# Attention's row maxima and scores in 32-row array tiles, four matmuls of each per half unit, in a transformer layer with experts

## The chip, the cores and the metric

One Trainium2 chip, all 8 NeuronCores, each with its own 4 of the 32 sequences; nothing passes between cores. The metric is the device time of the slowest core in microseconds. A core has TensorE (PE) for matmuls, VectorE (DVE), ScalarE (ACT) and GpSimd (POOL) for the rest, and SyncE (SP), which here only issues transfers. Each engine works through its instructions in the written order; they wait for each other with semaphores.

## The reference

```python
xn = layernorm(x)                                    # x: 32 x 256 x 128
out = x + attention(xn) + ffn(xn)
# attention: 16 heads of 8 dimensions, rotary embedding of q and k
scores = einsum('bqhd,bkhd->bhqk', q, k) / sqrt(8)
attn   = softmax(scores, axis=-1)                    # 256 x 256 per head
a      = einsum('bhqk,bkhd->bqhd', attn, v) @ Wo.T + bo
# ffn: router picks 4 of 32 experts (2 of 4 groups first), each expert 128 -> 64 -> 128
scores = sigmoid(tokens @ router.T); sfc = scores + router_bias
hidden = silu(gate(tokens)) * up(tokens)             # all experts
mixed  = sum of the 4 chosen experts' down(hidden), weighted; plus a shared expert 128 -> 128 -> 128
```

All in float32. Softmax subtracts each row's maximum before the exponential.

## The kernel before

**Sizes.** A core has 4 sequences of 256 tokens, taken as NT = 2 halves of 512 tokens. Every expert is computed for every token, two experts to a step of 128 rows: 16 pairs and the shared one, KINDS = 17, for each half of the tokens, so MU = 34 "experts" m. Attention is cut into AU = 16 units u (sequence b, group g of four heads).

**Precision.** Matmuls of the experts take one pass over numbers rounded to the format fp32r, three times: x1·w1, x1·w2, x2·w1, where x2 and w2 are what rounding left over (`product`, L448 to L452). For attention q and k are split the same way, and the three products are stacked along the rows: 8 dimensions x 3 = 24 rows for a head. To stack them, the split q and k of 512 tokens are written to memory (`spill`, six DMAs for each half of the tokens, L340) and read back in the stacked layout (`load_q` L355, `load_k` L361).

**Maxima and scores before.** The four heads of a unit lie below each other in KS[b], 4 x 24 = 96 rows. QM holds the queries of each head in its own 24 of 96 rows, with zeros elsewhere; POOL clears half of QM (L836) and a DMA of 1,536 KB copies the zeros to the other half (L400). A step s of `maxima` takes one head: two matmuls of 96 rows and 256 columns (L519) into one bank, and DVE takes the row maxima (L984). After four heads PE turns the 8 columns of maxima (`turn_max`, L554), ACT negates them into NM (L686) and sends them by a DMA into a 97th row of QM (L703); KS has ones in its 97th row. A step k of `scores` is then one matmul of 97 rows and 512 columns (L532), two heads against half of the keys, with the maximum already subtracted. ACT takes the exponential into PT (L712). `values` (L548) multiplies with V in 32-column tiles, four heads side by side; a column of ones in V gives the sums. ACT copies the result out (`keep_out`, L719), PE turns it (`turn_out`, L560), DVE divides (L990, L993), PE turns back (L565) and multiplies with Wo (L570).

**The experts.** `gate` and `up` go to the banks GB and UB, three matmuls each. ACT takes tanh (L726), DVE forms the two products (`gated` L1014, `times_up` L1020), POOL weights with the routing weights, spread over the rows in WB (`weighted`, L829), ACT rounds (L734), POOL forms the rest (L833), and three experts later `down` adds into YB.

**What sets the order.** A hand-written program of steps s, the same numbering on every engine. Before, a step has one head's maxima, one scores matmul of eight steps ago (BACK = 8), and every second step one gate, the other one up; `values` runs in pairs every second step. So an expert takes two steps, a unit four. The second routing (the choice of experts for tokens 512 to 1023) is ten parts of small DVE instructions, one every second step from step 6. "Turns" (transposes and the product with Wo) share one bank, MB, and its users are counted by `misc_done` and `misc_used`.

**The banks of PSUM.** GB, UB, one for maxima (in the first eight steps four), two for scores, PVB for values, YB, MB.

## Time and profile before

| | |
|---|---|
| median of 3 runs | 212.19 us (209.57 to 213.38) |
| the profiled execution, slowest core (core 1), span | 209.8 us |
| spans of the 8 cores in it | 204.0 to 209.8 us |
| PE busy | 169.4 us (81%), 974 matmuls |
| DVE busy | 144.4 us (69%) |
| POOL busy | 116.1 us (55%) |
| ACT busy | 101.4 us (48%) |
| DMA | 21.90 MB, mean 104 GB/s |

Busy shares are means over stretches with different limits, so they are to be read by stretch. In rows of the timeline the first number is the start, the second the time from the first start to the last end of the merged instructions. Durations of matmuls overlap: a matmul's record lasts until its last result has left the array, while the next has long begun. What a matmul costs is therefore the distance between two starts.

### The profile page before, as it was taken

The numbers are of one execution on the slowest core, as the hardware profiler recorded it, in microseconds if no ns is written. First come the engines' busy times: TensorE is split into PE (matmuls) and PEld (weight loads), VectorE is DVE, ScalarE is ACT, GpSimd is POOL, SyncE is SP. The second block draws the span as 40 slices with busy tenths as digits, with TensorE's granted clock in tenths as the row PEclk, the third lists the DMA queues.
The fourth block names the chain that finished last, engine by engine and source line by source line (L and its number), as shares of the span: only waits on it lengthen the run. The fifth ranks groups of instructions, "written<-read, shape, count | busy, mean of one in ns | idle before, by whom it ended". The sixth has DMA issues, their size and how long they took to land.

```text
span 209.8 us, 3991 instructions; the slowest of 8 cores (204.0 to 209.8 us)
## 1 busy us (share of the span) xinstructions
PE 169.4 (81%) x974; PEld 124.2 (59%) x974; DVE 144.4 (69%) x326; ACT 101.4 (48%) x202; POOL 116.1 (55%) x95
## 2 busy tenths in 40 slices
PE   0069991804969699978859999999999999999993
PEld 0067980703958366745637776676677667766642
DVE  3567999602497988899995566766676766772542
ACT  0056660310024636733734766566657467457561
POOL 8233493542066667853967694465566556647600
PEclk9999997665596969999988999999999999999997
DMA  3882822413793329379150304313241431421001
GB/s 99 214 320 82 245 64 99 159 64 88 170 179 86 96 100 248 125 233 195 48 138 4 101 13 105 94 32 93 64 100 54 102 76 29 103 75 27 5 0 50
DMA packets 14166, 21.90 MB, mean 104 GB/s; under 512 B 1568, under 2 KB 6944, under 8 KB 14048
## 3 DMA queue, kind: packets, MB, share of 16 engines
q1 hardware_dynamic: 13072, 20.96, 36.7%
q10 hardware_dynamic: 1072, 0.69, 1.3%
q8 instruction: 9, 0.15, 0.3%
q14 instruction: 13, 0.11, 0.2%
HBM read 16.19 MB, written 3.80 MB: 95 GB/s over the span
## 4 chain that ended last, share of the span: by engine, by line
PE 61%; DVE 12%; DMA 11%; issue 8%; SPq 4%; ACT 1%; POOL 1%; DVEq 0%; ACTq 0%; POOLq 0%
PE bank L450 11%; PE bank L451 10%; PE bank L452 10%; PE bank L519 10%; PE bank L548 7%; DMA spill<-qk 6%; PE bank L532 6%; SPq L340 4%; DMA x_all<-x 3%; DVE MX L984 3%; DMA QM<-spill 2%; PE bank L560 1%; DVE chain L1014 1%; PE bank L446 1%; PE bank L570 1%
## 5 line engine op out<-in xcount | busy, mean ns | idle before, releaser
L829 POOL TENSOR_TENSOR chain<-chain,WB 128x512 f32<-128x512 f32 x31 | 40.0, 1290 | 47.6 <-DVE chain L1020 38.1
L984 DVE TENSOR_REDUCE MX<-bank 128x2 f32<-128x512 f32 x64 | 43.8, 687 | 24.0 <-PE bank L519 23.6
L712 ACT ACTIVATE PT<-bank 128x512 f32<-128x512 f32 x64 | 38.1, 595 | 26.1 <-PE bank L532 26.1
L519 PE MATMUL bank<-KS,QM 96*128 96x256 f32 x128 | 30.8, 327 | 19.1 <-DVE MX L984 10.1
L519 PEld LDWEIGHTS bank<-KS,QM 96*128 96x128 f32 x128 | 24.0, 211 | 34.2 <-issue 31.0
L833 POOL TENSOR_TENSOR h<-chain,h 128x512 fp32r<-128x512 f32 x32 | 41.3, 1290 | 2.3 <-ACT h L734 2.3
L1014 DVE SCALAR_TENSOR_TENSOR chain<-chain,bank 128x512 f32<-128x512 f32 x34 | 23.2, 683 | 21.0 <-ACT chain L726 21.0
L726 ACT ACTIVATE chain<-bank 128x512 f32<-128x512 f32 x34 | 20.3, 598 | 27.6 <-PE bank L452 27.3
L450 PE MATMUL bank<-xs,wm 128*128 128x512 f32 x68 | 28.6, 421 | 4.9 <-DVE chain L1014 4.9
L451 PE MATMUL bank<-xs,wm 128*128 128x512 f32 x68 | 27.9, 410 | 0.0
L452 PE MATMUL bank<-xs,wm 128*128 128x512 f32 x68 | 27.8, 410 | 0.0
L532 PE MATMUL bank<-QM,KS 97*128 97x512 f32 x64 | 26.0, 406 | 0.0
L1020 DVE SCALAR_TENSOR_TENSOR chain<-chain,bank 128x512 f32<-128x512 f32 x34 | 23.2, 683 | 3.1 <-PE bank L452 2.4
L446 PE MATMUL bank<-tab 128*128 128x128 f32 x76 | 13.5, 352 | 10.8 <-DMA tab<-table 10.8
L734 ACT ACTIVATE h<-chain 128x512 fp32r<-128x512 f32 x34 | 21.2, 623 | 0.0
L548 PE MATMUL bank<-PT,V 128*32 128x256 f32 x256 | 20.4, 391 | 0.0
L446 PEld LDWEIGHTS bank<-tab 128*128 128x128 f32 x76 | 13.3, 265 | 11.1 <-issue 10.7
L450 PEld LDWEIGHTS bank<-xs,wm 128*128 128x128 f32 x68 | 13.5, 198 | 6.7 <-issue 6.6
L808 POOL TENSOR_TENSOR wm<-stage,wm 128x384 fp32r<-128x384 f32 x12 | 12.1, 1012 | 8.4 <-ACT wm L657 8.2
L450 PE MATMUL bank<-h,wm 128*128 128x512 f32 x34 | 15.8, 466 | 0.2 <-DVE h L1035 0.2
L452 PEld LDWEIGHTS bank<-xs,wm 128*128 128x128 f32 x68 | 13.5, 198 | 3.2
L532 PEld LDWEIGHTS bank<-QM,KS 97*128 97x128 f32 x64 | 12.4, 194 | 3.3 <-issue 0.4
(111 smaller groups left out, 247.3 us busy)
## 6 DMA issues: line engine op xcount, KB each, us to landing
WB<-wide SPq DMA_DIRECT2D x32, 256.0 KB, 4.3
spill<-qk SPq DMA_DIRECT2D x12, 256.0 KB
stage<-moe_w SPq DMA_DIRECT2D x2, 1152.0 KB, 11.8
QM<-QM SPq DMA_DIRECT2D x1, 1536.0 KB, 10.8
KS<-spill SPq DMA_DIRECT2D x4, 384.0 KB, 9.3
QM<-spill SPq DMA_DIRECT2D x16, 96.0 KB
WB<-moe_w SPq DMA_DIRECT2D x1, 960.0 KB, 13.2
y<-x_all SPq DMA_DIRECT2D x4, 128.0 KB, 1.9
```

Of the source, the lines that this page charges most:

```text
L446: pe.matmul(MB[:, 0:P], ident, ident, start=True, stop=True)
L450: pe.matmul(out, w1, x1, start=start, stop=False)
L451: pe.matmul(out, w2, x1, start=False, stop=False)
L452: return pe.matmul(out, w1, x2, start=False, stop=stop)
L519: last = pe.matmul(bank_of_max(s)[:, q * L:(q + 1) * L], QM[0:STACK, u % QM_SLOTS, h, q * P:(q + 1) * P], KS[b][0:STACK, g, :], start=True ...
L532: pe.matmul(SB[k % 2][:, :], KS[b][0:LMROW + 1, g, kb * P:(kb + 1) * P], QM[0:LMROW + 1, u % QM_SLOTS, 2 * hp:2 * hp + 2, :].rearrange("p ...
L548: last = pe.matmul(PVB[32 * j:32 * j + 32, (g % 2) * L:(g % 2 + 1) * L], V[:, b * QB + kb, GH * g + j, :], PT[:, k % 4, e * L:(e + 1) * L] ...
L712: act.activation(PT[:, k % 4, :], SB[k % 2][:, :], ACT.Exp, scale=1.0 / float(np.sqrt(np.float32(HD)))).then_inc(p_done, 1)
L829: pool.tensor_tensor(chain[:, m % CHAIN, :], chain[:, m % CHAIN, :], WB[:, w % WIDE_SLOTS, r % 2, :], ALU.mult).then_inc(c_done, 1)
L833: pool.tensor_tensor(h2[:, m % 2, :], chain[:, m % CHAIN, :], raw(h1[:, m % 2, :]), ALU.subtract).then_inc(h2_done, 1)
L984: v.tensor_reduce(MX[:, u % 2, h, :], bank_of_max(s)[:, :].rearrange("p (q c) -> p q c", q=QB), AX.X, ALU.max).then_inc(mx_used, 1)
L1014: v.scalar_tensor_tensor(ch, ch, 1.0, GB[:, :], ALU.add, ALU.mult).then_inc(a_done, 1)
```

## The change

Step numbers now count half units of attention: step s handles pair `s % 2` (two heads) of unit `s // 2`, one whole expert (gate and up), and the scores of three steps ago (LAG = 3); `values` runs once for each unit, four steps after it (VLAG = 4).

- A head's 24 rows of q and k start at 32 h (h = 0 to 3), so a matmul takes one 32-row strip of the array. QS holds the queries without zeros between; QM, its copy DMA and the DMAs of ones go. POOL clears QS and sets all of KS to one. The load of K is four DMAs of 24 rows instead of one of 96.
- `attention(s)`: four maxima matmuls (two heads, two blocks of 128 queries; the heads to different banks), then four score matmuls of 256 columns. Each group has its own wait ahead of its first matmul.
- DVE takes the maxima of two banks in one reduce of 1,024 columns, into columns 24, 56, 88 and 120 of an otherwise zero MX. PE turns MX with two full transposes, so that each head's maxima come out in the 25th row of its strip, and DVE subtracts the whole from QS (`shift_queries`). The 25th row of KS is ones. ACT's `negate` and its 16 DMAs go.
- ACT takes one exponential over two banks (1,024 columns) instead of two over one.
- MB, the bank of the turns, is now the first of the two maxima banks. A turn waits for this step's reduce, and the next maxima wait for the reader of each earlier turn.

```diff
@@ turns, steps
-BACK = 8
-PVLAG = 2
-FIRST_HALVES = {-3: 0, -2: 1, -1: 2, 2: 3}
-PAUSE = 6
+LAG = 3
+VLAG = 4
+FIRST_HALVES = {-2: 0, -1: 1}
+PAUSE = 3
-WARM_STEPS = {4: 6, 8: 6}
+WARM_STEPS = {0: 6, 1: 6, 2: 6}
-ROUTE_STEP = 6
+ROUTE_STEP = 3
@@ banks
-        GB, UB, MXB, SB, PVB, YB, MB = bank[0], bank[1], bank[2], bank[3:5], bank[5], bank[6], bank[7]
-        bank_of_max = lambda s: bank[2 + s % 4] if s < BACK else MXB
+        psum = stack.enter_context(nc.psum_tensor("psum", [P, 8, T], F32))
+        bank = [psum[:, n, :] for n in range(8)]
+        GB, UB, MXB, SB, PVB, YB, MB = bank[0], bank[1], bank[2:4], bank[4:6], bank[6], bank[7], bank[2]
@@ SP
-            sp.wait_ge(qm_clear, 1)
-            sp.dma_start(raw(QM[0:STACK, GROUPS:QM_SLOTS]), raw(QM[0:STACK, 0:GROUPS])).then_inc(qm_copied, 16)
@@ PE
+            def turn(use, emit, s):
...
+                wait(pe, mx_used, min(s + 1, HALVES))
                 wait(pe, misc_used, misc[use])
                 emit(use[1]).then_inc(misc_done, 1)
...
+            def attention(s):
+                n = s - LAG
+                if 0 <= s < HALVES:
...
+                    wait(pe, mx_used, s)
+                    wait(pe, misc_used, max([misc[use] + 1 for use in misc if step_of[use] < s], default=0))
+                if 0 <= s < HALVES:
+                    for block in range(2):
+                        for e in range(2):
+                            r = QUAD * (2 * pair + e)
+                            last = pe.matmul(MXB[e][:, block * L:(block + 1) * L], QS[r:r + ROWS, u, block * P:(block + 1) * P],
+                                             KS[r:r + ROWS, b, g, :], start=True, stop=True)
+                    last.then_inc(mx_done, 1)
+                if 0 <= n < HALVES:
...
+                    pe.wait_ge(misc_used, misc["max", nu] + 1)
+                    wait(pe, p_done, n)
+                    for block in range(2):
+                        for e in range(2):
+                            r = QUAD * (2 * npair + e)
+                            last = pe.matmul(SB[e][:, block * L:(block + 1) * L], KS[r:r + ROWS + 1, nb, ng, block * P:(block + 1) * P],
+                                             QS[r:r + ROWS + 1, nu, :], start=True, stop=True)
+                    last.then_inc(s_done, 1)
...
             def turn_max(u):
-                pe.wait_ge(mx_used, 4 * (u + 1))
-                return pe.transpose(MB[0:GH * QB, 0:P], MX[:, u % 2].rearrange("p h q -> p (h q)"), ident)
+                pe.wait_ge(mx_used, 2 * (u + 1))
+                for q in range(QB):
+                    last = pe.transpose(MB[:, q * P:(q + 1) * P], MX[:, q, :], ident)
+                return last
@@ PE, a step
+                attention(s)
+                if 0 <= m < MU:
+                    gate(m)
...
+                if 0 <= m - DOWN_LAG < MU:
+                    down(m - DOWN_LAG)
+                uses = turns_at(s)
+                for use in uses[:1]:
+                    turn(use, TURNS[use[0]], s)
+                if 0 <= m < MU:
+                    up(m)
+                for use in uses[1:]:
+                    turn(use, TURNS[use[0]], s)
+                u, r = divmod(s - VLAG, 2)
+                if r == 0 and 0 <= u < AU:
+                    values(u)
@@ ACT
-                act.activation(PT[:, k % 4, :], SB[k % 2][:, :], ACT.Exp,
+                act.activation(PT[:, 2 * pair:2 * pair + 2, :], psum[:, 4:6, :], ACT.Exp,
@@ DVE
+                columns = MX[:, :, :].rearrange("p q (h r) -> p h q r", r=QUAD)
+                v.tensor_reduce(columns[:, 2 * pair:2 * pair + 2, :, ROWS], psum[:, 2:4, :].rearrange("p e (q c) -> p e q c", q=QB),
+                                AX.X, ALU.max).then_inc(mx_used, 1)
+            def shift_queries(u):
+                v.wait_ge(misc_done, misc["max", u] + 1)
+                v.tensor_tensor(QS[:, u, :], raw(QS[:, u, :]), MB[:, 0:L], ALU.subtract).then_inc(misc_used, 1)
```

On PE, in the middle of the program (experts with all of attention beside them), the rows before read as follows: L519 are maxima, L532 scores, L548 `values`, L450 to L452 an expert's product, L554 a turn of maxima.

```order
L519 MATMUL bank<-KS,QM 128x256 [waits mx_used]
L519 MATMUL bank<-KS,QM 128x256
L450 MATMUL bank<-xs,wm 128x512 [waits a_done]
L451 MATMUL bank<-xs,wm 128x512
L452 MATMUL bank<-xs,wm 128x512
L532 MATMUL bank<-QM,KS 128x512 [waits m_in1,p_done]
L554 MATMUL bank<-tab,MX 8x128 [waits misc_used,mx_used]
L450 MATMUL bank<-h,wm 128x512 [waits h2_done]
```

And now, in the same region, L505 being maxima, L516 scores, L537 the turn of maxima, L427 to L429 an expert's product:

```order
L505 MATMUL psum<-KS,QS 128x256 [waits mx_used,misc_used]
L505 MATMUL psum<-KS,QS 128x256 x3
L516 MATMUL psum<-QS,KS 128x256 [waits misc_used,p_done]
L516 MATMUL psum<-QS,KS 128x256 x3
L427 MATMUL psum<-xs,wm 128x512 [waits a_done,w2_done]
L428 MATMUL psum<-xs,wm 128x512
L429 MATMUL psum<-xs,wm 128x512
L427 MATMUL psum<-h,wm 128x512 [waits h2_done]
L428 MATMUL psum<-h,wm 128x512
L429 MATMUL psum<-h,wm 128x512
L537 MATMUL psum<-tab,MX 128x128 [waits mx_used,misc_used]
L537 MATMUL psum<-tab,MX 128x128
```

Maxima and scores now stand together ahead of the gate, where an expert's product lay between them; the maxima also wait for the reader of the last turn, and `up` comes only behind the turn.

On DVE, same region, before (L984 a reduce of one head, L1014 `gated`, L1020 `times_up`):

```order
L984 TENSOR_REDUCE MX<-bank 128x2 [waits mx_done,misc_done]
L1014 SCALAR_TENSOR_TENSOR chain<-chain,bank 128x512 [waits t_done]
L984 TENSOR_REDUCE MX<-bank 128x2 [waits mx_done]
L1020 SCALAR_TENSOR_TENSOR chain<-chain,bank 128x512 [waits u_done,a_done]
L984 TENSOR_REDUCE MX<-bank 128x2 [waits mx_done]
```

and now (L949 a reduce of two heads, L954 `shift_queries`, L984 `gated`, L990 `times_up`):

```order
L949 TENSOR_REDUCE MX<-psum 128x2x2 [waits mx_done]
L954 TENSOR_TENSOR QS<-QS,psum 128x256 [waits misc_done]
L984 SCALAR_TENSOR_TENSOR chain<-chain,psum 128x512 [waits t_done]
L990 SCALAR_TENSOR_TENSOR chain<-chain,psum 128x512 [waits u_done,a_done]
L949 TENSOR_REDUCE MX<-psum 128x2x2 [waits mx_done]
```

Every second reduce is followed by the shift, which waits for PE's turn of what that reduce wrote; in the routing stretch a part of the routing stands between the shift and `gated`.

On SP, the loads around the third chunk of expert weights (L321), now:

```order
L321 DMA stage<-moe_w 128x3x768 [waits w2_done]
L343 DMA KS<-spill 24x4x256 [waits spilled2,ks_ones]
L343 DMA KS<-spill 24x4x256 x3
L343 DMA KS<-spill 24x4x256 [waits spilled2,ks_ones]
L343 DMA KS<-spill 24x4x256 x3
L362 DMA WB<-wide 64x2x512 [waits c_done]
```

Before, the two loads of KS (one DMA each) stood ahead of the chunk, and the spread into WB directly behind it.

## Rows read from the trace of the kernel before

**Rows 1.** Busy time by stretch: length, busy us (instructions) by engine, clock, DMA share, GB/s.

```profile
0.00:61.35 61.35, 34.76 (x171) 30.25 (x171) 37.97 (x118) 18.09 (x34) 27.75 (x23) 0.83 0.53 148
61.35:111.65 50.30, 40.73 (x216) 28.94 (x217) 44.81 (x105) 25.30 (x53) 32.99 (x28) 0.90 0.51 137
111.65:197.70 86.05, 85.98 (x537) 60.64 (x536) 56.58 (x95) 53.18 (x108) 54.67 (x45) 1.00 0.26 65
197.70:209.80 12.10, 7.95 (x54) 4.35 (x52) 5.03 (x9) 4.87 (x9) 0.64 (x1) 0.91 0.07 22
```

**Rows 2.** Timeline, PE alone, 165 to 169 us: start, length, line, tiles, count.

```profile
165.76 0.48 PE L450 MATMUL bank<-h,wm 128*128 128x512 f32 x1
...
166.54 0.40 PE L519 MATMUL bank<-KS,QM 96*128 96x256 f32 x2
...
166.78 0.40 PE L450 MATMUL bank<-xs,wm 128*128 128x512 f32 x1
...
167.48 0.40 PE L532 MATMUL bank<-QM,KS 97*128 97x512 f32 x1
...
167.81 0.64 PE L548 MATMUL bank<-PT,V 128*32 128x256 f32 x8
...
168.38 0.50 PE L519 MATMUL bank<-KS,QM 96*128 96x256 f32 x2
...
168.72 0.40 PE L450 MATMUL bank<-xs,wm 128*128 128x512 f32 x1
```

**Rows 3.** Timeline, all engines, 151 to 152.3 us (PEld: weight loads).

```profile
151.09 0.16 PEld L548 LDWEIGHTS bank<-PT,V 128*32 128x32 f32 x8 [0.17 <-issue]
...
151.66 0.50 PE L519 MATMUL bank<-KS,QM 96*128 96x256 f32 x2
...
151.89 0.19 PEld L450 LDWEIGHTS bank<-xs,wm 128*128 128x128 f32 x1
...
152.01 0.19 PEld L451 LDWEIGHTS bank<-xs,wm 128*128 128x128 f32 x1
...
152.27 0.69 DVE L984 TENSOR_REDUCE MX<-bank 128x2 f32<-128x512 f32 x1 [0.70 <-PE bank L519]
```

**Rows 4.** Page, costliest groups: busy us, mean ns | idle before, releaser.

```profile
L984 DVE TENSOR_REDUCE MX<-bank 128x2 f32<-128x512 f32 x64 | 43.8, 687 | 24.0 <-PE bank L519 23.6
```

**Rows 5.** Waits, 61.3 to 111.6 us: total us, times, longest.

```profile
DVE MX L984 <- PE bank L519: 2.4, 8, 0.5
```

**Rows 6.** Timeline of SP, 0 to 130 us: start and length of issuing.

```profile
19.09 0.52 SPq L400 DMA_DIRECT2D QM<-QM  x1
...
24.74 8.73 SPq L340 DMA_DIRECT2D spill<-qk  x6
...
66.16 9.57 SPq L340 DMA_DIRECT2D spill<-qk  x6
...
88.95 7.45 SPq L380 DMA_DIRECT2D WB<-wide  x4
```

**Rows 7.** Timeline, all engines, 49 to 60 us.

```profile
49.38 1.57 PE L519 MATMUL bank<-KS,QM 96*128 96x256 f32 x4 [8.30 <-DMA QM<-spill]
...
51.61 0.76 PE L519 MATMUL bank<-KS,QM 96*128 96x256 f32 x2 [0.66 <-DMA QM<-spill]
...
53.88 2.76 PE L446 MATMUL bank<-tab 128*128 128x128 f32 x12
...
58.98 1.20 DVE L946 TENSOR_SCALAR sc<-sc 128x64 f32<-128x64 f32 x1
```

**Rows 8.** Timeline, all engines, 197 to 210 us.

```profile
197.70 0.69 DVE L1014 SCALAR_TENSOR_TENSOR chain<-chain,bank 128x512 f32<-128x512 f32 x1 [1.54 <-ACT chain L726]
...
204.35 0.26 DVE L990 RECIPROCAL rs<-bank 128x16 f32<-128x16 f32 x1 [1.65 <-PE bank L560]
...
206.16 0.69 DVE L1006 TENSOR_TENSOR x_all<-bank,x_all 128x512 f32<-128x512 f32 x1 [1.15 <-ACT OTn L686]
...
207.07 0.42 DVE L1009 TENSOR_TENSOR x_all<-bank,x_all 128x256 f32<-128x256 f32 x1 [0.22 <-PE bank L570]
```

323 lines of the change are left out of this document (133 added, 190 removed).

## The prediction

> **What bounds the kernel now.** I read the busy table by stretches first, cutting the span where DVE starts `gated` (the first product with a gate result, L1014) of expert 2, 12 and 33 [rows 1, 8]. There are 34 experts (17 for each half of the tokens). Four stretches follow, with different limits. Up to 61.35 the kernel waits for transfers and start-up chains. From 61.35 to 111.65 DVE works on the second routing between everything else: 44.8 of 50.3 us busy, 10 experts, 5.03 us each. From 111.65 to 197.70 PE is busy 85.98 of 86.05 us at the full clock, 21 experts, 4.10 us each: here alone PE time is end time. The last 12.10 us are a tail. So the same saving on PE is worth much in the third stretch and little in the second, where the reader should look at DVE.
>
> In the PE-bound stretch the timeline gives prices as distances between starts, since the durations overlap [rows 2]: a 512-column expert matmul 0.233 us (three from 166.78 to 167.48), a maxima group (two of 256 columns) 0.24 us (166.54 to 166.78), a score matmul 0.23 us, a `down` of three matmuls 0.78 us. Going over to the 32-column tiles of `values` costs 0.10 us (167.48 to 167.81, less 0.23), and the eight records of one `values` pair take 0.57 us until the next group starts; the maxima group behind it takes 0.34 instead of 0.24. Summed for two experts: 12 gate and up matmuls 2.80, two downs 1.56, four maxima groups 1.16 (two of them dearer by 0.10), four scores 0.92, `values` twice 1.34, turns about 0.45; 8.2 us, which is the 2 x 4.10 found.
>
> **The change, part by part.**
>
> *Attention's matmuls.* Counts of columns stay: 128 maxima matmuls of 256 columns, and the scores go from 64 of 512 to 128 of 256. New is that two neighbours lie in different 32-row strips and different banks. What the trace has nearest is `values`: its column tiles start together, all eight weight loads within 0.16 us [rows 3]. I take the same for a pair of row tiles: one pair per 0.12 us, so 0.48 us for maxima and scores of a half unit. Below lies 0.36 (the scores lie in the strips that the maxima leave free, so they may overlap too); above lies no overlap, 8 x 0.12 = 0.96. The value taken is nearest to the `values` rows. Per two experts maxima and scores cost 0.96 where they cost 2.08. Against that stand one more change of tiling (five instead of four, +0.10) and two transposes of 0.11 for the maxima where one was (+0.11). `values` runs once per unit with 16 records instead of twice with eight, which saves one change: -0.10.
>
> The row that speaks against this is that 128-column loads follow each other no closer than 0.12 us (151.89 and 152.01) [rows 3], though those were in the full array. By the Trainium skill, "TensorE: Matmul & The Clock Gate", section "LDWEIGHTS (loading the stationary operand)", a load costs its columns over 1.2 GHz whatever its rows, about 107 ns here; eight in a row would take 0.86 us and leave no gain, and the section on packing small matmuls says that loads into other row groups do overlap. Only the row-tiled kernel's trace can decide; it is rival B. The 0.10 us for a change of tiling agrees with the drain in "TensorEngine Tiling (Array Packing)", section "Key Properties".
>
> *The shared bank.* Before, the turns had a bank of their own. Now MB is the first maxima bank. So a turn waits for this step's reduce, and the next maxima wait for the reader of the turn. I lay out two half units with the prices above; a reduce of 1,024 columns is put at 1.22 us: 0.69 for 512 [rows 4] and twice the 0.27 by which DVE's 512 columns (0.69) exceed its 256 (0.42) [rows 8]; back to back each takes 0.09 less, the reduce starts 0.39 us after the last maxima matmul (0.50 group and 0.11 us more) [rows 3], 128x256 from PSUM is 0.42 on DVE [rows 8], a signal 0.10. Odd half unit from 0: gate 0.57 to 1.27, down to 2.03 (with the tables above 0.76), reduce 0.51 to 1.73, so the maxima's turn starts at 2.03 without a wait, shift 2.54 to 2.96, `up` to 2.95, next half unit at 3.06. Even half unit: `times_up` holds DVE to 4.07, reduce to 5.29, so the turn, ready at 5.12, waits to 5.39: a stall of 0.27. Then a turn of 0.44 or 0.22, `up` 0.70, `values` 0.09 + 1.03: the pair ends at 7.65 or 7.43. Four experts take 15.08 us, 3.77 each. Over 21: -0.33 x 21 = -6.9 us. Two turns lie behind `up` with nothing to cover their readers (the maxima's turn in step 15, y in step 23), about 1.0 us each: +2.1. Half of the possible second overlap, about -1.2. Sum of this stretch **-6** (bounds -9 to +2).
>
> *The routing stretch.* DVE's 44.8 us [rows 1] contain 20 reduces, 0.60 from one start to the next operation's = 12.0; now 10 at 1.13 = 11.3. Added are 5 shifts at 0.35 to 0.42 (+1.9), each behind a round trip from the reduce over PE and back, 0.10 + 0.11 + 0.39 = 0.6 us, in which DVE, being in order, does nothing: +3. In exchange DVE's waits for the maxima go, 2.4 us over eight waits [rows 5], by perhaps half, and the separate wait for twice as many groups. Sum **+2** (-1 to +5). ACT loses the 16 negations with their DMAs and 32 of 64 exponentials' fixed cost; it was at half load (25.3 of 50.3 us) [rows 1], so that is worth nothing here.
>
> *The start.* The 1,536 KB copy of zeros into QM goes. It kept DMA busy from 19 to 27, and the spill issued at 24.74 had to follow it [rows 1, 6]; the second spill, with no such copy ahead, still took 9.57 us to issue against 8.73, so I expect 1.5 us (0 to 3) and not the copy's whole length. The first maxima now need all four heads' rows: before, the first started at 49.38 and the fourth head's at 51.61 [rows 6, 7], so the new start is 51.6 - 1.5 = 50.1. From there routing 1 could start on DVE 9.6 us later (58.98). Now: reduce 0 ends at 2.1, but 12 warm records of 0.21 (2.56 us at the low clock: 2.76 for twelve, less the last one's end [rows 7]) hold PE to 3.1; reduce 1 ends at 5.2, its turn and shift at 6.4; the next warm 12 hold PE to 8.3 (7.0 at the full clock), reduce 2 ends at 10.5, reduce 3 at 12.7, the shift at 14.1 (11.8 at the full clock). Take 13: 63.1 instead of 59.0, **+4** (+2 to +6.5). Where four banks of maxima ran ahead before, one pair now waits for its own reduce, and no cover is there.
>
> *The queue of SP.* Loads of K are four DMAs instead of one, and eight K loads stand behind the experts' third chunk and ahead of the spread that left at 88.95 [rows 6]: about 0.7 us each, 6 us later than now. Its rows are needed two to three experts later, 10 to 15 us, so zero; rival C is that it isn't.
>
> *The tail.* The last `values` now stand in step 34 instead of four half steps after the last gate, so `turn_out` no longer stands behind the last `down`, with DVE's division 6.65 us after the last gate product (204.35, 197.70) [rows 8]: **-1.5** (-0.5 to -2.5).
>
> Sum: +4 + 2 - 6 - 1.5 = **-1.5 us** on the profiled 209.8. The three runs have the median 212.19, 2.4 above this execution; I carry the difference over: 210.7, say **210.5 us**.
>
> **The rivals.** *A, faster: the overlap pays in full and DVE is not stretched.* For it speaks that DVE's busy time leaves 5.5 us of the routing stretch free [rows 1]. Start +2, routing 0, PE stretch -8, tail -2.5: 203.7 us. *B, slower: loads of row tiles follow one another.* The same layout with a block of 0.96 gives 4.08 us per expert, so the PE stretch turns from -6 to +1.7 (only the two uncovered turns are left): +6.2, 218.4 us. It decides from a block of about 0.8 us. For it speaks the 0.12 us between loads, against it the 0.16 us for eight loads of `values` [rows 3]. *C, the WB rows come late.* Weighting on POOL stands until they land; up to 3 us, 211 to 213.5, within 2%. *D, slower: the shared bank is dearer than 0.27 us for two experts.* If DVE comes to its reduce later than laid out, each 0.1 us per expert costs 3.1 us over 31 experts; above 0.19 us per expert the kernel is slower by 2%. At 0.3 it is 219.8 us. Against it: DVE is busy only 56.6 of 86.05 us in that stretch [rows 1].
>
> **How the numbers follow.** Forecast 0.40 (206.5 to 214.5), A 0.25, B 0.15, C 0.10, D 0.10. About 2%, 4.2 us, is what a measurement of this kernel can tell from no change. Faster: A and a tenth of the forecast, 0.30; slower: B, D and the forecast's upper end, 0.27; the rest 0.43. The range leaves out the far half of A and the greater part of B and D: 203.0 to 217.5.
>
> **What the changed profile would show.** The first gate product of expert 2 near 65 (start), expert 12 near 117 (routing), expert 33 near 197, and 10.6 us of tail. Of a maxima and score block: from its first matmul to the gate's first 0.57 us if pairs overlap, above 1.0 by B. On DVE, a reduce of 1.2 us and a shift 0.8 us behind its end. On PE, idle time released by the reduce in even half units, 0.27 us each; if that is 1 us, D. PE below the full clock in the PE-bound stretch would make all of this wrong, as would a reduce much longer than 1.22.

## The result

| | median | range | runs |
|---|---|---|---|
| before | 212.19 us | 209.57 to 213.38 | 5 |
| after | 219.73 us | 218.77 to 220.81 | 5 |

The ratio is 1.041 (95% interval 1.033 to 1.049): the changed kernel is slower by 4%, 7.5 us. Forecast were 210.5 us (range 203.0 to 217.5), so a time within 2% of before; 219.7 is above the range. In some executions the cores of one die run slower at a lower granted clock; the ratios leave such executions out, and rows come from cores that are not in that state.

**The profile after.** The page of the changed kernel, slowest core (core 4, 219.3 us): busy times, the chain of work that ended last by engine, and the groups of the new reduce and of the shift.

```profile
PE 167.6 (76%) x1066; PEld 113.9 (52%) x1066; DVE 143.7 (66%) x310; ACT 98.2 (45%) x154; POOL 119.3 (54%) x96
...
PE 43%; DVE 18%; DMA 14%; issue 14%; SPq 5%; ACT 3%; POOL 1%; DVEq 1%; ACTq 0%; POOLq 0%
...
L949 DVE TENSOR_REDUCE MX<-psum 128x4 f32<-128x1024 f32 x32 | 39.1, 1223 | 21.7 <-PE psum L505 21.7
...
L954 DVE TENSOR_TENSOR QS<-QS,psum 128x256 fp32r<-128x256 f32 x16 | 6.7, 421 | 16.3 <-PE psum L537 16.3
```

PE is busy for a smaller share (76%, before 81%), though it has 1,066 matmuls instead of 974. In the chain PE's share fell from 61% to 43% and DVE's rose from 12% to 18%; 14% is "issue", time in which the engine waited for nothing that the page can name, where it was 8% before. The reduce has the forecast length (1,223 ns against 1.22), and 32 of them take 39.1 us where 64 took 43.8 [rows 4]. The shift's 16.3 us of idle time before it, 1.02 us each, released by PE's turn L537, is new.

Busy time of the same core by stretch. The cuts stand where DVE starts `gated` (now L984) of expert 2, 12 and 33, as in [rows 1]; same columns.

```profile
0.00:67.08 67.08, 36.80 (x198) 30.31 (x198) 39.15 (x118) 18.84 (x34) 31.17 (x24) 0.88 0.42 116
67.08:116.76 49.68, 40.77 (x264) 26.10 (x260) 41.99 (x102) 26.39 (x41) 33.22 (x28) 0.89 0.49 141
116.76:204.60 87.84, 81.68 (x568) 52.17 (x567) 57.24 (x83) 50.07 (x75) 53.09 (x44) 0.98 0.23 59
204.60:219.30 14.70, 8.32 (x45) 5.32 (x43) 5.27 (x10) 2.91 (x5) 1.78 (x2) 0.71 0.07 19
```

| stretch | before, core 1 | after, core 4 | change | forecast | change of the median over 8 cores |
|---|---|---|---|---|---|
| start, to expert 2 | 61.35 | 67.08 | +5.7 | +4 | +6.5 |
| routing, 2 to 12 | 50.30 | 49.68 | -0.6 | +2 | -0.2 |
| PE-bound, 12 to 33 | 86.05 | 87.84 | +1.8 | -6 | +0.8 |
| tail | 12.10 | 14.70 | +2.6 | -1.5 | +1.7 |
| span | 209.8 | 219.3 | +9.5 | -1.5 | +9.9 |

(The last column takes the same cuts on every core of the two profiled executions; medians of parts need not add up to that of the span. The slowest cores' spans differ by 2 us more than the medians of the runs do.) The expected gain of the PE-bound stretch isn't there at all: PE has less to do (81.68 us busy in 87.84) and stands for 6 us, where it stood for 0.07 before.

**A typical pair of half units**, timeline of the same core, all engines (start, length, engine, line; in brackets the idle time before and what ended it). L505 maxima, L516 scores, L427 to L429 an expert's product, L537 the turn of maxima, L544 `turn_out`, L949 reduce, L954 shift.

```profile
175.80 0.39 PE L505 MATMUL psum<-KS,QS 24*128 24x256 f32 x2
...
175.81 0.39 PE L516 MATMUL psum<-QS,KS 25*128 25x256 f32 x2
...
176.41 1.23 DVE L949 TENSOR_REDUCE MX<-psum 128x4 f32<-128x1024 f32 x1 [0.68 <-PE psum L505]
...
177.51 0.40 PE L429 MATMUL psum<-h,wm 128*128 128x512 f32 x1
...
178.00 0.41 PE L537 MATMUL psum<-tab,MX 128*128 128x128 f32 x2
...
178.51 0.42 DVE L954 TENSOR_TENSOR QS<-QS,psum 128x256 fp32r<-128x256 f32 x1 [0.88 <-PE psum L537]
...
179.08 0.50 PE L505 MATMUL psum<-KS,QS 24*128 24x256 f32 x4
...
179.40 0.50 PE L516 MATMUL psum<-QS,KS 25*128 25x256 f32 x4
...
179.84 0.50 PE L427 MATMUL psum<-xs,wm 128*128 128x512 f32 x1
...
180.24 1.22 DVE L949 TENSOR_REDUCE MX<-psum 128x4 f32<-128x1024 f32 x1
...
181.82 0.63 PE L544 MATMUL psum<-tab,OT 128*128 128x128 f32 x4 [0.32 <-DVE MX L949]
...
184.07 0.39 PE L505 MATMUL psum<-KS,QS 24*128 24x256 f32 x2
```

First the good part. Where nothing held them (175.80), maxima and scores in different strips start 0.01 us apart, and the eight are done in 0.44 us (175.80 to the gate at 176.25 in the same timeline): the overlap is there, rival B is out. The Trainium skill, "TensorE: Matmul & The Clock Gate", section "The mechanism" (Part 3, on packing small matmuls), says that a weight load overlaps with matmuls under way if it goes to another row group (strip). The trace agrees: the first loads of the maxima and of the scores start at 175.80 and 175.81 us, beside the matmuls.

Then the losses. *Odd half unit* (175.80 to 179.08, 3.28 us; laid out 3.06). The reduce ends at 177.64, the last `down` matmul started at 177.51 and makes room at 177.74. The turn starts at 178.00, 0.36 us behind the reduce's end; I had put 0.10. (The reduce also started 0.61 us behind the first maxima where 0.51 was laid out: the last maxima matmuls start 0.22 us behind the first, not 0.12, as the scores run beside them.) *Even half unit* (179.08 to 184.07, 4.99; laid out 4.59). The shift comes between and holds `gated` (from 178.85) and `times_up` (179.64 to 180.33 in the same timeline), the reduce follows at once and ends at 181.46, and the turn starts at 181.82, again 0.36 us later. PE had been ready since 181.33 (its last `down` matmul started at 181.10). The block behind the shift also takes longer: maxima at 179.08, scores only at 179.40, gate at 179.84, so 0.76 us instead of 0.44 (0.66 in most even half units, with 0.23 between maxima and scores). Two half units take 8.27 us (8.21 to 8.27 around here, 7.95 to 8.5 in most of the stretch) where 7.54 were laid out and 8.2 were found before. That is 0.7 us for two experts, 7.4 us for 10.5 such pairs.

Two other things are in the stretch of this core. The two half units with an uncovered turn, for which 1.0 us each was added, took 4.92 and 5.28 us, 1.6 and 2.0 more than other odd ones. And behind the second of them the clock fell:

```profile
161.62 0.50 PE L505 MATMUL psum<-KS,QS 24*128 24x256 f32 x4 [1.26 <-DVE x_all L979]
...
163.59 0.63 PE L428 MATMUL psum<-h,wm 128*128 128x512 f32 x1
```

PE stood for 1.26 us for the reader of the turn of y, the experts' sum, and from about 163 to 166 a matmul took 0.63 us instead of 0.39 (granted clock 0.50 from 164 to 166 us, that is 1.2 GHz). Cores 4 and 7 have such a spell here and take 87.8 us for the stretch, the other six, without it, 86.0 to 86.3. Core 0 had the same wait (1.25 us) and kept its clock. So 1.5 of the 7.8 us that the stretch of core 4 missed by are this spell; by the medians of the cores the stretch missed by 6.8 us.

**The start**, same timeline:

```profile
50.90 0.80 PE L505 MATMUL psum<-KS,QS 24*128 24x256 f32 x4 [5.80 <-DMA QS<-spill]
...
51.63 2.93 PE L423 MATMUL psum<-tab 128*128 128x128 f32 x12
...
54.49 0.79 PE L505 MATMUL psum<-KS,QS 24*128 24x256 f32 x4
55.39 1.23 DVE L949 TENSOR_REDUCE MX<-psum 128x4 f32<-128x1024 f32 x1 [2.36 <-PE psum L505]
...
56.98 0.66 PE L537 MATMUL psum<-tab,MX 128*128 128x128 f32 x2 [1.70 <-DVE MX L949]
...
60.13 0.70 PE L505 MATMUL psum<-KS,QS 24*128 24x256 f32 x4
...
65.72 1.12 DVE L912 TENSOR_SCALAR sc<-sc 128x64 f32<-128x64 f32 x2
```

First maxima at 50.90 (forecast 50.1), the second group 3.6 us later (forecast 3.1), since the warm matmuls (L423) stand in between, the turn again 0.36 behind the reduce's end (55.39 + 1.23 = 56.62), the third group 9.2 us behind the first (8.3). Routing starts at 65.72, before at 58.98 [rows 7].

**The routing stretch**, same timeline (L795 POOL's `weighted`, L901 a small routing operation):

```profile
92.84 1.28 POOL L795 TENSOR_TENSOR chain<-chain,WB 128x512 f32<-128x512 f32 x1 [2.68 <-DMA WB<-wide]
...
93.15 1.06 DVE L901 TENSOR_TENSOR above<-sfc,t 128x64 f32<-128x64 f32 x1
...
95.69 0.20 DVE L901 TENSOR_TENSOR above<-sfc,t 128x64 f32<-128x64 f32 x1
```

The same DVE instruction takes 1.06 us while POOL works (it ends 0.1 us behind POOL's instruction) and 0.20 us while POOL stands. The 63 small operations of the routing took 21.4 us in this stretch before and take 16.2 now (medians over the cores), with the same shapes.

**The tail**, same timeline:

```profile
209.52 0.26 DVE L960 RECIPROCAL rs<-psum 128x16 f32<-128x16 f32 x1 [1.62 <-PE psum L544]
...
210.09 0.68 DVE L1005 TENSOR_TENSOR h<-chain,h 128x512 fp32r<-128x512 f32 x1
...
210.92 0.77 PE L427 MATMUL psum<-h,wm 128*128 128x512 f32 x1 [1.51 <-DVE h L1005]
...
211.49 0.63 PE L428 MATMUL psum<-h,wm 128*128 128x512 f32 x1
...
213.69 1.19 PE L554 MATMUL psum<-woT,OTn 128*128 128x128 f32 x4 [0.72 <-ACT OTn L667]
```

The division did come earlier: 4.92 us behind the last gate product (204.60 to 209.52), before 6.65 [rows 8]. But the last rounding of DVE (L1005 at 210.09), which the last `down` (210.92) needs, now stands in DVE's queue behind this division, which waits for `turn_out`; PE stood for 1.51 us and then ran at the low clock of 1.2 GHz (0.63 us for the matmul at 211.49, which takes 0.39 at the full 2.4 GHz; the mean granted clock of this stretch is 0.71, before 0.91).

### The profile page after: what moved, and what is told of

The parts are those of the page before. It is cut to its first block, busy times and chain, and to the rows that moved or that the text cites. A ratio compares the mean times of both kernels' runs of the same rounds, so it can differ in the third digit from the quotient of the medians.

```text
span 219.3 us, 3952 instructions; the slowest of 8 cores (213.6 to 219.3 us)
## 1 busy us (share of the span) xinstructions
PE 167.6 (76%) x1066; PEld 113.9 (52%) x1066; DVE 143.7 (66%) x310; ACT 98.2 (45%) x154; POOL 119.3 (54%) x96
## 4 chain that ended last, share of the span: by engine, by line
PE 43%; DVE 18%; DMA 14%; issue 14%; SPq 5%; ACT 3%; POOL 1%; DVEq 1%; ACTq 0%; POOLq 0%
PE psum L427 9%; DVE MX L949 8%; DMA woT<-wo_w 7%; PE psum L429 7%; PE psum L428 7%; DMA spill<-qk 6%; PE psum L530 6%; DVE chain L984 4%; PE psum L505 4%; PE psum L537 3%; PE psum L423 2%; PE psum L544 2%; SPq L321 1%; DMA QS<-spill 1%; SPq L327 1%
## 5 line engine op out<-in xcount | busy, mean ns | idle before, releaser
L795 POOL TENSOR_TENSOR chain<-chain,WB 128x512 f32<-128x512 f32 x31 | 39.8, 1285 | 55.9 <-DVE chain L990 39.5
L684 ACT ACTIVATE PT<-psum 128x1024 f32<-128x1024 f32 x32 | 32.8, 1025 | 50.9 <-PE psum L516 50.9
L949 DVE TENSOR_REDUCE MX<-psum 128x4 f32<-128x1024 f32 x32 | 39.1, 1223 | 21.7 <-PE psum L505 21.7
L427 PE MATMUL psum<-xs,wm 128*128 128x512 f32 x68 | 34.3, 504 | 13.7 <-DVE chain L984 12.3
L429 PE MATMUL psum<-xs,wm 128*128 128x512 f32 x68 | 28.2, 415 | 0.0
L428 PE MATMUL psum<-xs,wm 128*128 128x512 f32 x68 | 28.2, 415 | 0.0
L990 DVE SCALAR_TENSOR_TENSOR chain<-chain,psum 128x512 f32<-128x512 f32 x34 | 23.4, 687 | 7.3 <-PE psum L429 4.5
L706 ACT ACTIVATE h<-chain 128x512 fp32r<-128x512 f32 x34 | 21.4, 629 | 13.2 <-POOL chain L795 10.4
L984 DVE SCALAR_TENSOR_TENSOR chain<-chain,psum 128x512 f32<-128x512 f32 x34 | 23.1, 681 | 6.3 <-ACT chain L698 5.6
L423 PE MATMUL psum<-tab 128*128 128x128 f32 x88 | 16.0, 356 | 12.7 <-DMA tab<-table 12.7
L505 PE MATMUL psum<-KS,QS 24*128 24x256 f32 x128 | 17.1, 345 | 9.3 <-DMA QS<-spill 5.8
L427 PEld LDWEIGHTS psum<-xs,wm 128*128 128x128 f32 x68 | 13.6, 201 | 20.1 <-issue 16.4
L698 ACT ACTIVATE chain<-psum 128x512 f32<-128x512 f32 x34 | 20.2, 595 | 6.3 <-PE psum L429 6.2
L423 PEld LDWEIGHTS psum<-tab 128*128 128x128 f32 x88 | 15.5, 268 | 13.2 <-issue 12.9
L505 PEld LDWEIGHTS psum<-KS,QS 24*128 24x128 f32 x128 | 10.6, 198 | 21.1 <-issue 21.1
L530 PE MATMUL psum<-PT,V 128*32 128x256 f32 x256 | 17.6, 394 | 0.0
L954 DVE TENSOR_TENSOR QS<-QS,psum 128x256 fp32r<-128x256 f32 x16 | 6.7, 421 | 16.3 <-PE psum L537 16.3
L427 PE MATMUL psum<-h,wm 128*128 128x512 f32 x34 | 14.7, 434 | 2.1 <-DVE h L1005 2.1
L516 PE MATMUL psum<-QS,KS 25*128 25x256 f32 x128 | 16.3, 329 | 0.0
L429 PEld LDWEIGHTS psum<-xs,wm 128*128 128x128 f32 x68 | 13.6, 200 | 3.3
```

The costliest lines, as they stand in the source:

```text
L423: pe.matmul(YB[:, 0:P], ident, ident, start=True, stop=True)
L427: pe.matmul(out, w1, x1, start=start, stop=False)
L428: pe.matmul(out, w2, x1, start=False, stop=False)
L429: return pe.matmul(out, w1, x2, start=False, stop=stop)
L505: last = pe.matmul(MXB[e][:, block * L:(block + 1) * L], QS[r:r + ROWS, u, block * P:(block + 1) * P], KS[r:r + ROWS, b, g, :], start=True ...
L530: last = pe.matmul(PVB[32 * j:32 * j + 32, (g % 2) * L:(g % 2 + 1) * L], V[:, b * QB + kb, GH * g + j, :], PT[:, j, kb * L:(kb + 1) * L], ...
```

## The experiments

Theory: PE's waits at the shared bank are the loss (rival D), and they are long because PE passes waits that are queued behind a blocked one one at a time (theory Q). Rivals: the row tiles themselves cost more than laid out; warm matmuls and DVE's order set the start and the tail, so that the bank matters little. All ratios are to the kernel before on the same chip (211.2 to 211.4 us). Runs were made on different chips; differences to `after` taken from the ratios are up to 1 us from those in microseconds given below.

**1. The turns in a bank of their own** (`own_bank`).

```diff
-        GB, UB, MXB, SB, PVB, YB, MB = bank[0], bank[1], bank[2:4], bank[4:6], bank[6], bank[7], bank[2]
+        GB, UB, MXB, SB, PVB, YB, MB = bank[0], bank[1], bank[2:4], bank[4:6], bank[7], bank[7], bank[6]
@@ turn
-                wait(pe, mx_used, min(s + 1, HALVES))
@@ attention
-                    wait(pe, misc_used, max([misc[use] + 1 for use in misc if step_of[use] < s], default=0))
```

The bank is gained by leaving something out: `values` and `down` share one bank, each `down` overwrites, and the division's reciprocal is an addition, so the result is not that of the reference. Number and sizes of the instructions stay.

> The turns get a bank of their own (MB), so a turn no longer waits for this step's reduce and the maxima no longer wait for the readers of turns. The bank comes from letting values and down share one, with two waits that keep them apart; the attention output and the sum over experts are therefore not those of the reference (each down overwrites, and the division by the row sums is an addition of 1 of the same shape); the number and size of the instructions stay. Theory S (the shared bank): in the stretch from the gate product of expert 12 to that of expert 33 PE loses 0.49 us in an even half unit to the reduce, and once each about 1.3 and 1 us behind y and the weights' turn; the 0.26 us in odd half units stay, since the turn of the maxima needs this reduce in any case. So 21 experts fall from 87.8 to about 79 to 81 us, and the kernel from 219.7 to 210 to 213 us. Theory W (the tiles): the gain that I forecast is eaten by changes of tiling and by weight loads behind each wait, the waits of the turns being covered; then the stretch stays above 86 us and the kernel above 218 us.

Measured: 209.62 us, ratio 0.990 (0.986 to 0.995), 4.9% below after. Its PE-bound stretch (core 4), same columns as above:

```profile
117.48:196.07 78.59, 75.36 (x568) 49.78 (x567) 56.10 (x84) 50.82 (x75) 53.21 (x43) 1.00 0.25 66
```

And its timeline, L951 being the reduce, L554 a turn for `wo`:

```profile
162.44 1.23 DVE L951 TENSOR_REDUCE MX<-psum 128x4 f32<-128x1024 f32 x1 [0.68 <-PE psum L503]
...
163.81 0.41 PE L537 MATMUL psum<-tab,MX 128*128 128x128 f32 x2
...
166.95 0.61 PE L554 MATMUL psum<-woT,OTn 128*128 128x128 f32 x4
```

The PE-bound stretch falls from 87.84 to 78.59, with the clock at 1.00: 7.5 us less than before. The shared bank, with the waits that come with it, costs 9.3 us in this stretch on the slowest cores and 7.7 us by the medians of the cores (86.3, 78.6), which leave out the spell at the low clock. Start and routing stay near `after` (65.8 and 51.7 us; about 1 us shorter each by the medians), which is why the whole gains only 1%. The turn now comes 0.14 us behind the reduce (162.44 + 1.23 = 163.67), and the turn of the even half unit (166.95) doesn't wait for the reduce (166.05 to 167.27) at all. Two half units take 7.36 us here, 7.49 over the whole stretch. So the tally of matmuls was right in sum, and rival D holds; that the tiles cost more than laid out is out.

**2. The turn of an even half unit behind `up`** (`even_behind_up`), on PE and DVE.

```diff
-                for use in uses[:1]:
+                early = uses[:1] if s % 2 or s >= HALVES else []
+                for use in early:
...
-                for use in uses[1:]:
+                for use in uses[len(early):]:
```

> In even half units (steps 0 to 31) the turn (out, back, wo) is issued behind up instead of ahead of it, with its reader on DVE behind times_up; values follows and covers the reader. Nothing else changes, all work is done. Theory S: the 0.49 us that PE waits for the reduce in 13 even half units go, 10 of them in the PE-bound stretch: 5 us less there, the kernel at 213 to 216 us. Theory W: no more than 1 us less, or more time, since the bank's reader now comes later.

Measured: 215.67 us, ratio 1.022 (1.017 to 1.027), 1.8% below after; PE-bound stretch 83.4 us (median of the cores 83.8, after 86.3). So a wait moved to a place where it doesn't bite gives back about a third of the bank's cost: 2.5 of 7.7 us by the medians, half of the 5 us that I expected in this stretch.

**3. Fewer and more waits in front of a turn** (`wait_order`, `more_waits`). In `after` a turn of maxima has three wait instructions ahead of it: reduce (mx_used), reader of the last turn (misc_used), and the reduce again. `turn_out` has as many (its third is for OT), the turns `back` and `wo` have two. `wait_order` puts the one that blocks last and leaves out repetitions; `more_waits` has the blocking one three times.

```diff
@@ wait_order: turn
-                wait(pe, mx_used, min(s + 1, HALVES))
                 wait(pe, misc_used, misc[use])
+                if use[0] == "out":
+                    pe.wait_ge(ot_done, use[1] + 1)
+                wait(pe, mx_used, min(s + 1, HALVES))
@@ turn_max, turn_out
-                pe.wait_ge(mx_used, 2 * (u + 1))
-                pe.wait_ge(ot_done, c + 1)
@@ more_waits: turn
-                wait(pe, mx_used, min(s + 1, HALVES))
+                for _ in range(3):
+                    wait(pe, mx_used, min(s + 1, HALVES))
```

> Only PE's waits ahead of a turn change: misc_used (and ot_done) first, then mx_used, and mx_used no longer twice. What is ordered stays the same. The trace of the changed kernel shows 0.36 us from the end of the reduce to the turn, where the kernel with a bank of its own shows 0.14; between them lie two more wait instructions of the turn, passed one after the other. Theory Q (each wait queued behind the released one costs PE about 0.1 us): in the PE-bound stretch 15 turns lose two such waits and 6 lose one, so 36 x 0.105 = 3.8 us less; the kernel at 215 to 217 us. Rival: 0.36 us is the price of reloading the array after a stall, whatever stands in the queue; then under 0.5 us.

> The changed kernel with mx_used waited for three times instead of once ahead of each turn; each further wait is met as soon as the first is. Theory Q: the 21 turns of the PE-bound stretch become 0.21 us dearer, 4.4 us there, and a part of as much in the routing stretch: the kernel at 224 to 226 us. Rival: a wait that is already met costs nothing, within 0.5 us of the changed kernel.

Measured: `wait_order` 214.19 us, ratio 1.019 (1.010 to 1.028), 5.5 us below after (4.6 by the ratios) and a little below the expected range; `more_waits` 227.45 us, 1.077 (1.070 to 1.083), 7.7 us above after and above its range. Nothing that is computed has changed. From the timeline of `wait_order` (core 4):

```profile
162.57 1.23 DVE L949 TENSOR_REDUCE MX<-psum 128x4 f32<-128x1024 f32 x1 [0.68 <-PE psum L507]
...
163.95 0.41 PE L538 MATMUL psum<-tab,MX 128*128 128x128 f32 x2
```

and of `more_waits` (core 0):

```profile
169.15 1.23 DVE L950 TENSOR_REDUCE MX<-psum 128x4 f32<-128x1024 f32 x1 [0.68 <-PE psum L506]
...
170.95 0.41 PE L538 MATMUL psum<-tab,MX 128*128 128x128 f32 x2 [0.30 <-issue]
```

From the reduce's end to the turn it is 0.15 us in the first (162.57 + 1.23 = 163.80, turn 163.95), 0.36 in `after`, 0.57 in the second (170.38, 170.95). In order of the waits queued behind the blocked one these are none, two and four: 0.105 us for each, and 0.15 for the first. The turns with one and three fit in between: `back` and `wo` start 0.25 us behind the reduce in `after`, and `wo` 0.46 us in `more_waits` (174.41, 174.87). The rival, a fixed price for starting again after a stall, is out. The share of "issue" in the chain does not measure this: it is 10% in `wait_order` and in `more_waits` alike. Two half units take 7.8 to 7.9, 8.2 to 8.3 and 8.65 to 8.75 us, so each 0.21 us at a turn is worth about 0.4 us there, once in the odd and once in the even half unit. Of what `more_waits` adds, 4.0 us lie in the PE-bound stretch (4.4 expected), 2.4 in the routing stretch and 1.0 in the start (medians of the cores).

**4. The scores without a wait of their own** (`one_wait`): the wait for the exponential stands ahead of the maxima's waits.

```diff
@@ attention
+                    if 0 <= n < HALVES:
+                        wait(pe, p_done, n)
                     wait(pe, mx_used, s)
                     wait(pe, misc_used, max([misc[use] + 1 for use in misc if step_of[use] < s], default=0))
...
-                    pe.wait_ge(misc_used, misc["max", nu] + 1)
-                    wait(pe, p_done, n)
+                    if s >= HALVES:
+                        pe.wait_ge(misc_used, misc["max", nu] + 1)
+                        wait(pe, p_done, n)
```

> The kernel after with one edit: the wait of the four scores (for the exponential that read their banks) stands ahead of the maxima's own waits, so that all eight matmuls of a half unit are released together. Theory R: where the maxima are held back, the scores' own waits are queued behind them and pass only after them, so the scores start 0.23 to 0.32 us behind the first maxima (179.08 and 179.40), where they start 0.01 us behind them in a half unit that nothing held (184.07 and 184.08); a block then takes 0.66 to 0.75 us to the gate instead of 0.44. With one group of waits every block should read 0.01 and about 0.44, unless the gate is held otherwise: in the half units behind the shift, `gated` ends at 179.53 and the gate, which overwrites its bank, can start some 0.15 us later, 179.68 instead of 179.84. So 0.16 us in every second half unit, 16 of them: 2.6 us, 217.1 us, ratio to the kernel before 1.028. Its rival: the group's own wait costs nothing, since the gate is held by the bank anyway: 219.7 us, ratio 1.040.

Measured: 219.63 us, ratio 1.040 (1.035 to 1.045): nothing. From its timeline (core 2; L507 maxima, L519 scores, L547 `turn_out`):

```profile
179.43 0.39 PE L507 MATMUL psum<-KS,QS 24*128 24x256 f32 x2
...
179.44 0.39 PE L519 MATMUL psum<-QS,KS 25*128 25x256 f32 x2
...
180.02 0.47 PE L427 MATMUL psum<-xs,wm 128*128 128x512 f32 x1
...
180.59 1.22 DVE L952 TENSOR_REDUCE MX<-psum 128x4 f32<-128x1024 f32 x1
...
182.16 0.63 PE L547 MATMUL psum<-tab,OT 128*128 128x128 f32 x4 [0.51 <-DVE MX L952]
```

The mechanism is as expected: the block behind the shift starts together (179.43, 179.44), and the gate comes after 0.59 us. Over the stretch it is 0.60 us in the even half units, where `after` has 0.66 in most and 0.76 in the one shown above; the odd ones, which nothing held, stay at 0.44. The time isn't gained, and my expectation failed for a reason that it had not weighed. The turn of that half unit waits for the reduce, and the reduce for DVE's order (shift, two products), not for the gate. PE is early and waits longer: "[0.51 <-DVE MX L952]" where `after` has 0.32. The PE-bound stretch stays at 86.4 us (86.3, medians).

**5. The warm matmuls** (`no_warm`): those behind the second and third maxima go.

```diff
-WARM_STEPS = {0: 6, 1: 6, 2: 6}
+WARM_STEPS = {0: 6}
```

> The twelve warm records of steps 1 and 2 are left out, those of step 0 stay. My reading of the start: the first reduces, turns and shifts stand in one chain, and warm matmuls hold PE beyond it in step 1 (51.6 to 54.5, where the reduce that the maxima wait for ends at 53.0) and in step 2 (57.4 to 60.1, where the shift ends at 58.2). Then routing 1 starts 3 to 3.5 us earlier, at about 62.5, and the kernel is at 216 to 217.5 us. The rival: the warm matmuls bring the granted clock up earlier; without them it stays low for longer, experts 2 to 4 take longer, and the kernel is at 219 us or above.

Measured: 216.91 us, ratio 1.027 (1.022 to 1.032), 2.8 us below after. The first `gated` of expert 2 stands at 62.83 on the slowest core (after 67.08; medians of the cores 62.0 and 64.6). The timeline (core 7, first maxima at 50.05) shows the second and third group of maxima 2.4 and 6.2 us behind the first, where they stood 3.6 and 9.2 behind it, now released by DVE:

```profile
52.44 0.80 PE L505 MATMUL psum<-KS,QS 24*128 24x256 f32 x4 [1.58 <-DVE MX L949]
...
56.26 0.79 PE L505 MATMUL psum<-KS,QS 24*128 24x256 f32 x4 [0.68 <-DVE QS L954]
```

The first gates run at the low clock for it (0.80 us for a record at 59.52, 0.50 for the same one in `after`), which costs less than the warm matmuls took.

**6. The kernel before without its copy of zeros** (`no_copy`): the only part of the change in it.

```diff
-            sp.dma_start(raw(QM[0:STACK, GROUPS:QM_SLOTS]), raw(QM[0:STACK, 0:GROUPS])).then_inc(qm_copied, 16)
...
-            pool.memset(raw(QM[0:STACK, 0:GROUPS]).rearrange("p u h c -> p (u h c)"), 0.0).then_inc(qm_clear, 1)
+            pool.memset(raw(QM[0:STACK, 0:QM_SLOTS]).rearrange("p u h c -> p (u h c)"), 0.0).then_inc(qm_clear, 1)
```

> The kernel before with one edit: POOL clears all eight slots of QM and the 1,536 KB copy of zeros is not issued. This is the part of the change that I put at 1.5 us. If the spill waited for the copy, the first maxima start at about 47.5 to 48 instead of 49.4, and the kernel is 1 to 2 us below the kernel before; if the spill's own pace sets its end, the difference is under 0.5 us.

Measured: 210.32 us, ratio 0.996 (0.992 to 1.000). On the slowest cores the first reduce starts at 48.42 instead of 50.25, 1.8 us (forecast 1.5); but the first maxima of the kernel before start anywhere from 45.7 to 50.1 on the eight cores, and their medians are 47.5 and 46.3, 1.2 us apart. At the end 0.9 us are left, at the edge of what can be told from none.

**7. DVE's last rounding ahead of the division** (`tail_order`).

```diff
+                if m - 2 == MU - 1:
+                    rest_h(m - 2)
...
-                    if MU - LAST_H <= m - 2 < MU:
+                    if MU - LAST_H <= m - 2 < MU - 1:
```

> On DVE the rest of the last expert (rest_h of 33) is put ahead of the last division instead of behind it. In the changed kernel the last h was rounded by 208.2 us, but its rest started at 210.1, behind the division that waits for PE's turn at 208.8; PE then stood 1.5 us and its granted clock fell. Theory: the rest starts at about 208.3, the last down 1.8 us earlier, and the tail after the last gate product is 14.7 - 2 to 3 = 12 to 12.7 us. Rival: the division and what follows it (back, wo, add, store) is the longer chain; then the tail shrinks by under 0.5 us.

Measured: 217.12 us, ratio 1.032 (1.025 to 1.040), 2.6 below after. This interval and that of `after` (1.033 to 1.049) overlap, so the whole alone would not show it; the stretch does: the tail takes 11.7 us on the slowest core (median of the cores 11.7, after 13.8). Timeline of its core 7:

```profile
207.48 0.69 DVE L1005 TENSOR_TENSOR h<-chain,h 128x512 fp32r<-128x512 f32 x1 [0.40 <-ACT h L706]
...
208.36 0.48 PE L427 MATMUL psum<-h,wm 128*128 128x512 f32 x1
...
210.63 0.68 PE L554 MATMUL psum<-woT,OTn 128*128 128x128 f32 x4 [0.72 <-ACT OTn L667]
```

The rounding starts at 207.48 instead of behind the division, the last `down` follows `turn_out` without a wait, and PE keeps its clock (0.68 us for the product with Wo, after 1.19).

**8. The edits together** (`combo`: 2, `wait_order`, 5 and 7) **and with the fourth** (`combo_one_wait`).

> All that the runs so far point to, all work done: turns of even half units behind up, waits in the new order, no warm matmuls in steps 1 and 2, the last rest ahead of the last division. If the savings add up (even turns -4, waits -2, since only odd turns now meet a late reduce, warm -2.8, tail -2) the kernel is at 208 to 210 us, under the kernel before (211 to 212). If they overlap, as the waits are then covered already, 210 to 212 us.

> The same edit on the kernel of the four edits (209.96 us). There the turns stand behind `up`, so nearly every block is held by the reader of a turn: 15 of the 18 blocks between 111.5 and 183 read 0.23 to 0.30 us from the first maxima to the first scores, and 0.66 to 0.73 us to the gate. Theory R: in the half units behind a divide the gate is not held by its bank and gains the whole 0.22 us; in those behind a shift it gains 0.06 (163.64, with `gated` ended at 163.43 and 0.15 behind it). 16 x 0.22 x 0.7 + 16 x 0.06 = 3.4 us at most: 206.6 to 208 us, ratio to the kernel before 0.978 to 0.985. Its rival, nothing gained: 210 us, ratio 0.995.

Measured: `combo` 209.96 us, ratio 0.995 (0.990 to 1.000); `combo_one_wait` 207.00 us, ratio 0.982 (0.977 to 0.987). The second does all the work of the reference and beats both kernels, the one before by 1.8%. An even half unit of it (core 7; L509 maxima, L521 scores, L552 a turn that now stands behind `up`):

```profile
142.96 0.39 PE L509 MATMUL psum<-KS,QS 24*128 24x256 f32 x2
...
142.97 0.38 PE L521 MATMUL psum<-QS,KS 25*128 25x256 f32 x2
...
143.56 0.47 PE L427 MATMUL psum<-xs,wm 128*128 128x512 f32 x1
...
145.72 0.38 PE L552 MATMUL psum<-tab,ON 128*128 128x128 f32 x2
```

The same edit that gave nothing in 4 gives 3.0 us here (207.00 against 209.96; 2.7 by the ratios), 2.2 of them in the PE-bound stretch (82.6 to 80.3, medians of the cores). Two things differ from 4, and both are in it. In the odd half units the block was not held at all in `after` (0.01 us from maxima to scores), but in `combo` it is held by the reader of the turn that now stands behind `up` (0.23 us, and 0.66 to the gate); there the edit makes the block 0.22 us shorter and the half unit 0.15 (3.22 to 3.07). In the even half units the block is 0.07 shorter (0.67 to 0.60), as it was in 4, and here it is passed on (4.47 to 4.35): the turn at 145.72 starts 0.23 us behind the matmul ahead of it, so without a wait, and nothing waits for the reduce. The even half units bear out the reading in 4; the larger part of the gain is a loss that the moved turns had brought.

## Why the prediction was wrong

By its own steps:

- *Attention's matmuls.* Right in sum: the layout without its stall gave 7.27 us for two experts (7.54 less 0.27), and with the bank of its own 7.36 was measured (7.49 over the stretch). In detail it was partly luck. Where nothing holds the block, not only pairs overlap but maxima with scores too, the lower bound of the forecast: 0.44 us to the gate, where 0.57 was laid out. Against that `gated` and `times_up` on DVE start 0.79 us apart, where 0.60 was laid out, and the reduce starts 0.10 later.
- *The shared bank.* This step failed, and its stretch is 7.8 of the 11 us (1.5 of them the spell at the low clock). The structure of the layout was right (odd: hidden, even: wait for the reduce), but the term "a signal 0.10" was mis-sized. It was 0.36 at the turns of maxima and `turn_out`, 0.15 for the signal and 0.21 for two wait instructions queued behind the blocked one, and 0.25 at the turns with one such wait. That made a wait out of the odd half unit's zero (laid out 2.03 us after the block's start, the turn came at 2.20; with 0.15 it is ready in time, as in `wait_order`, where it starts 1.99 us behind the block) and was worth 0.26 of the 0.63 us by which the even one's turn was late (6.02 us after the odd block's start, laid out 5.39); the rest of that came with the odd half unit and with DVE's two products behind the shift. In numbers: -6 forecast, +1.8 found, -7.5 with the turns in a bank of their own (experiment 1), and taking away the queued waits alone gives 3.2 us back (84.6 against 87.8 on the slowest cores, 83.1 against 86.3 by the medians). By the medians the stretch missed by 6.8 us, so the mis-sized signal is about half. The rest is DVE's latency itself, of which experiment 2 takes 2.5 us off the path, the block behind the shift (0.66 to 0.76 us to the gate, laid out 0.57) and the two uncovered turns (1.6 and 2.0 us for 1.0 each); how it divides among these is not shown.
- *Rival D* named the shared bank, with 3.1 us for each 0.1 us per expert and 219.8 us at 0.3; found were 0.35 per expert in the PE-bound stretch and 219.73 us. That the two totals agree is luck: the routing stretch lost nothing of what D put there, and start and tail, which D left as forecast, lost 5.8 us more than forecast. It had a chance of one in ten, because I argued from DVE's free time in that stretch. That was the wrong argument: DVE had time enough, and the loss is latency on the way from DVE to PE and back.
- *The routing stretch.* +2 forecast, -0.6 found (-0.2 by the medians), within its bounds, but by a term that the sum did not have. The shifts cost 2.1 us and 4.4 us of waits (forecast 1.9 and 3), and the reduces save 1.5 us (13.7 to 12.2). What made up for the rest are the small routing operations, 5.2 us shorter by the medians with the same shapes. The rows of the result suggest that they meet less of POOL's work now; no run tests this. The loads on SP's queue came late as forecast, the spread at 98.77 against 88.95 [rows 6], and POOL stood twice for WB (2.68 and 4.40 us; before 0.2), but no wait of PE or DVE in this stretch is put down to POOL: rival C had no price.
- *The start.* +4 forecast, +5.7 found (bounds +2 to +6.5; the medians say +6.5). 2.5 to 4 us of it are warm matmuls (experiment 5), which the layout had in it at the low clock's price and then discounted ("take 13" of 14.1; it became 14.8). The copy of zeros is worth about what was said, in `no_copy` (1.8 us on the slowest cores, 1.2 by the medians); in `after` the first maxima of core 4 start only 0.7 us ahead of 51.6, though the median of the cores (50.1) is where the forecast put it.
- *The tail.* -1.5 forecast, +2.6 found. The division came 1.7 us earlier, as said. What was missed is what stands behind it in DVE's queue: the last rounding, 1.5 us of PE's time, and then the low clock. Moved ahead of it the tail is 11.7, 0.4 below before. I had asked what the division no longer waits for, not what waits for the division.

The remaining part that I can't settle: the slowest core of `after` is almost 6 us longer than its quickest (213.6 to 219.3), and differences of single stretches between cores reach 2 us, so terms below 1 us in the table above are not resolved.

## What to carry to other kernels

When a bank or buffer comes to be shared, price each handover with the full path from row to row: the end of the producer to the start of the consumer, with the wait instructions that the new code has, and put the wait that blocks last. Where an engine waits in an alternation with another, shortening the work ahead of that wait gains nothing until the wait has been moved away (experiment 4, and the even half units of 8). When a wait is moved, look where it bites now; an edit that was worth nothing before may take that off. For each instruction that becomes earlier or later on an engine in order, list what stands behind it.

## What was unexpected of the hardware

PE passes wait instructions whose condition is already met at 0.105 us each when they are queued behind one that blocked: 0.15, 0.25, 0.36, 0.46 and 0.57 us from the end of the reduce to the turn with none, one, two, three and four behind it; and the kernel's time went 214.2, 219.7, 227.5 us (none, `after`, two more). In the same way two groups of matmuls to different strips, which start 0.01 us apart when nothing holds them, start 0.23 to 0.32 us apart when the second has its own waits behind a blocked first.

A small DVE operation of 128x64 took 0.20 us while POOL stood and 1.06 us while POOL worked, ending 0.1 us behind POOL's instruction. This was read from the timeline and not tried by an experiment.
